# Two transformer layers on eight cores: four experts' rows spread by TensorE instead of by DMA, and a new order of work

## Chip, cores and metric

The kernel runs on all 8 cores of one Trainium2 chip. Each core takes one sequence of 512 tokens and does the whole computation for it; the cores exchange nothing. The metric is device time in microseconds of the slowest core.

## What is computed

Both layers take `x`, normalise it, and add `s * g` to it, where `s` is attention and `g` the SiLU of an expert layer. Everything is float32; D is 128, with 16 heads of 8.

```
x  = L0_attn_x                                  # per core 512 x 128
xn = layernorm(x)
s  = causal attention(xn), 16 heads, rotated q and k
e  = argmax(xn @ gate_w.T)                      # one of 8 experts
g  = silu(xn + expert_w[e] @ xn)
x  = x + s * g
xn = layernorm(x)
s  = attention(xn) with biases and a slope * distance per head, no mask
w  = softmax(xn @ Wg), the two largest kept and normalised   # 8 experts
g  = silu(sum_e w[e] * (relu(xn @ W1[e]) @ W2[e]))           # W1[e] 128x256, W2[e] 256x128
x  = x + s * g
```

## The kernel before

The 512 tokens are kept in two halves (`t` 0 and 1) of two blocks of 128. The heads lie in four groups (`g`) of four members (`m`). Layer 0's expert work goes over all tokens at once, layer 1's by halves.

The work is cut into steps with names, such as `("sel", l, n, g, t)`. `work()` lists for each step its engines, a duration that the planner supposes, what it needs, and a rank. `list_schedule()` plays these against each other and so fixes the order of every engine; the engines run their lists strictly in order and wait on semaphores. Ranks (`RANK`), supposed durations and the numbers of PSUM banks per kind of result (`MOST`) therefore decide what stands ahead of what. Where the planner sees TensorE idle for longer than `WARM_GAP`, it puts products on zeros there (`warm`, 384 columns, L687), whose results nobody reads. The names of the steps, in the order of a layer:

- `ln`, `xn`, `xnT`: statistics (VectorE, with a power on GpSimd), normalisation, and transposition on TensorE with a copy by ScalarE (L846). `proj`, `hi`, `lo`: q and k, split in a rounded part and the rest.
- `sel`: TensorE picks a group's rows of q or k, with 32 rows of the array (L723, L725). ScalarE places k at once with one copy per member, four in all (L890), or writes `k_rows`, which SP's queue then moves by four DMAs (`kz`). `zero`: ScalarE fills `k_heads` with zeros ahead of that, eight copies (L897); `ones` fills `v_ext` (L900).
- `s`: scores with queries on the partitions (L742), of which VectorE takes row maxima (L1120, L1123). `mx`, `mT`: GpSimd splits the maxima and TensorE turns them into the rows of q (`q_maxed`). `st`: transposed scores (L758), whose exponentials ScalarE writes to `probs` (L920). In layer 0 GpSimd masks them (L1207). `pv`: weighted values (L776), tiled in columns. `oc`, `oT`, `onT`, `wo`: copying, normalising, transposing and the output projection (L802).
- `gate`, `gate2`: small operations of VectorE that end in `weight` (tokens x 8). `ohT`: this is transposed to `ohT` (8 x tokens, copied by ScalarE, L906).
- `bc`: SP's queue stores `ohT` to DRAM and reads each expert's row back into all 128 partitions of `spread[e]` (L662). `xe`: GpSimd multiplies it with `xnT` in place (L1215). `y0`: in layer 0 TensorE sums over the eight experts (L818); `silu` is VectorE's addition and ScalarE's tanh (L953). In layer 1 `h` (L826) and `y1` (L835) are the two products per expert and per half of F, with ScalarE's relu between them.
- `gated` (L1161) and `res` (L1172): `s * g` and the residual. In layer 1 `ln` of a half needs `res` of that half.

## Time and profile before

| | |
|---|---|
| three runs | 184.00, 184.17, 184.44 us; median 184.17 |
| profiled execution | 184.57 us |
| its span on the slowest core (core 1) | 182.8 us; the others 179.5 to 182.6 |
| TensorE busy | 169.3 us (93%), the products on zeros included |
| ScalarE, VectorE, GpSimd busy | 118.7, 114.8, 45.4 us |

The span is the time from the first to the last instruction of a core. Busy time of TensorE contains all products, useful or not, and their ends are modelled. The clock granted to TensorE is either half or full; a number between them is a mean over a stretch.

### The profile page before, as it was taken

The page shows a single profiled execution, that of the slowest core. Times are in us where ns is not written, and L with a number is a line of the kernel's source. Part 1 is how long each engine was busy: PE and PEld are TensorE (multiplying, and loading weights), DVE is VectorE, ACT ScalarE, POOL GpSimd, SP SyncE. Part 2 cuts the span into 40 slices and gives each one's busy share as a digit, 9 for nine tenths or more (in the row PEclk, how much of TensorE's full clock was granted, in tenths as well). Part 3 has the DMA queues.
Part 4 walks back from the last instruction along what each step waited for, and adds up shares of the span by engine and source line. Part 5 has one row for each costly group of instructions (what it writes and reads, how often), then busy time and mean ns, then how long its engine had stood idle before and what let it go on. Part 6 is the DMA issues. An engine that isn't in the chain of part 4 may idle for free.

```text
span 182.8 us, 4053 instructions; the slowest of 8 cores (179.5 to 182.8 us)
## 1 busy us (share of the span) xinstructions
PE 169.3 (93%) x1260; PEld 128.9 (71%) x1260; DVE 114.8 (63%) x356; ACT 118.7 (65%) x257; POOL 45.4 (25%) x87
## 2 busy tenths in 40 slices
PE   7669869999999999898999899999999999999992
PEld 3358638958677667585567687897786889689751
DVE  7319756627998795636559678899392895006133
ACT  7993998795546708778177423892894829594921
POOL 5200000475973211420107503900000000004011
PEclk9969995559999999999999999999999999999998
DMA  6870008994000000000469349100000000000001
GB/s 162 204 267 4 2 7 242 135 379 167 0 5 2 0 0 4 0 4 15 104 90 145 84 25 170 42 0 0 4 2 4 0 0 4 0 0 4 0 5 57
DMA packets 6420, 10.68 MB, mean 58 GB/s; under 512 B 744, under 2 KB 4344, under 8 KB 6144
## 3 DMA queue, kind: packets, MB, share of 16 engines
q1 hardware_dynamic: 6256, 10.29, 24.1%
q8 instruction: 12, 0.20, 0.4%
q10 hardware_dynamic: 144, 0.13, 0.2%
q14 instruction: 8, 0.07, 0.1%
HBM read 9.20 MB, written 0.29 MB: 52 GB/s over the span
## 4 chain that ended last, share of the span: by engine, by line
PE 78%; ACT 11%; DVE 5%; issue 3%; POOL 1%; ACTq 0%; DVEq 0%
PE bank L758 15%; PE bank L742 15%; PE bank L776 13%; PE bank L835 8%; PE bank L826 5%; PE bank L818 4%; ACT k_heads L897 4%; PE bank L694 4%; ACT k_heads L890 3%; PE warm_ps L687 3%; PE bank L785 2%; DVE row_max L1123 2%; PE bank L750 2%; PE bank L704 2%; PE bank L723 1%
## 5 line engine op out<-in xcount | busy, mean ns | idle before, releaser
L920 ACT ACTIVATE probs<-bank 128x512 f32<-128x512 f32 (+1 forms) x112 | 55.5, 575 | 16.2 <-PE bank L758 11.9
L1123 DVE TENSOR_REDUCE row_max<-bank 128x1 f32<-128x512 f32 x64 | 40.2, 683 | 23.7 <-PE bank L742 23.4
L742 PE MATMUL bank<-k_heads,q_rows 128*128 128x512 f32 (+3 forms) x128 | 45.3, 425 | 2.2 <-ACT q_rows L874 1.7
L758 PE MATMUL bank<-q_maxed,k_heads 128*128 128x256 f32 x224 | 44.6, 314 | 0.0
L758 PEld LDWEIGHTS bank<-q_maxed,k_heads 128*128 128x128 f32 x224 | 35.4, 198 | 7.6 <-issue 4.9
L1120 DVE CUSTOM_DVE_ANT_0 bank<-bank,in_second_s 128x256 f32<-128x256 f32 (+1 forms) x64 | 29.6, 519 | 7.1 <-PE bank L742 7.1
L742 PEld LDWEIGHTS bank<-k_heads,q_rows 128*128 128x128 f32 x128 | 23.6, 210 | 6.4 <-issue 2.9
L776 PE MATMUL bank<-probs,v_ext 128*32 128x256 f32 (+1 forms) x448 | 25.8, 373 | 0.9 <-POOL probs L1207 0.8
L1198 POOL CAST max_part<-row_max 128x8 fp32r<-128x8 f32 x16 | 3.2, 198 | 91.0 <-DVE row_max L1123 54.3
L1215 POOL TENSOR_TENSOR spread<-xnT,spread 128x256 f32<-128x256 f32 (+1 forms) x24 | 21.3, 917 | 7.4 <-DMA spread<-expert_rows 7.4
L776 PEld LDWEIGHTS bank<-probs,v_ext 128*32 128x32 f32 x448 | 14.2, 111 | 10.4 <-POOL probs L1207 1.8
L835 PE MATMUL bank<-hid,in_w_s 128*128 128x256 f32 x64 | 18.6, 380 | 0.0
L687 PE MATMUL warm_ps<-warm_in 128*128 128x384 bf16 x76 | 17.3, 375 | 1.2 <-DVE warm_in L964 1.2
L890 ACT ACTIVATE k_heads<-bank,in_rows_s 32x256 fp32r<-32x256 f32 x36 | 16.8, 466 | 1.4 <-PE bank L725 0.6
L947 ACT ACTIVATE hid<-bank 128x256 f32<-128x256 f32 x32 | 12.1, 387 | 8.5 <-PE bank L835 6.6
L826 PE MATMUL bank<-spread,in_w_s 128*128 128x256 f32 x64 | 16.7, 380 | 0.0
L826 PEld LDWEIGHTS bank<-spread,in_w_s 128*128 128x128 f32 x64 | 11.7, 190 | 1.7 <-issue 0.3
L687 PEld LDWEIGHTS warm_ps<-warm_in 128*128 128x128 bf16 x76 | 7.9, 111 | 6.8 <-issue 2.4
L1207 POOL TENSOR_SCALAR_AFFINE_SELECT probs<-probs 128x512 f32<-128x512 f32 x16 | 9.8, 637 | 9.7 <-ACT probs L920 9.7
L835 PEld LDWEIGHTS bank<-hid,in_w_s 128*128 128x128 f32 x64 | 11.0, 189 | 1.1
L929 ACT COPY o_sb<-bank 128x256 f32<-128x256 f32 x16 | 6.0, 374 | 8.4 <-PE bank L776 8.2
L1128 DVE TENSOR_TENSOR q_maxed<-bank,q_rows 128x256 fp32r<-128x256 f32 x16 | 6.6, 419 | 5.5 <-PE bank L750 5.4
(122 smaller groups left out, 191.0 us busy)
## 6 DMA issues: line engine op xcount, KB each, us to landing
spread<-expert_rows SPq DMA_DIRECT2D x8, 256.0 KB, 6.1
in_w_s<-in_w SPq DMA_DIRECT2D x2, 1024.0 KB, 12.2
spread<-expert_rows SPq DMA_DIRECT2D x16, 128.0 KB, 6.4
in_second_s<-in_second SPq DMA_DIRECT2D x1, 645.5 KB, 10.0
in_rope_s<-in_rope SPq DMA_DIRECT2D x1, 512.0 KB, 6.9
in_expert_s<-in_expert SPq DMA_DIRECT2D x1, 512.0 KB, 10.9
k_heads<-k_rows SPq DMA_DIRECT2D x4, 128.0 KB, 2.7
k_heads<-k_rows SPq DMA_DIRECT2D x4, 96.0 KB, 2.8
```

What stands on the lines that cost most here:

```text
L687: pe.matmul(warm_ps[:, 0:WARM_COLUMNS], warm_in[:, 0:P], warm_in[:, 0:WARM_COLUMNS], start=True, stop=True)
L742: mm = pe.matmul(bank[:, c:c + n], q_rows[:, g, P * qb:P * qb + P], k_heads[:, g, m, 0:n], start=True, stop=True)
L758: mm = pe.matmul(bank[:, c:c + queries(t, q0)], k_heads[:, g, m, P * kb:P * kb + P], q_maxed[:, g, q0:HCOLS * (t + 1)], start=True, stop=True)
L776: mm = pe.matmul(bank[ROWS * m:ROWS * m + ROWS, HCOLS - n:HCOLS], v_ext[l][:, kb, MEMBERS * g + m, :], probs_of(l, g, t)[:, i, m, c:c + n] ...
L826: pe.matmul(bank[:, 0:HCOLS], col["w1"][:, c], spread[e][:, cols_of(t)], start=True, stop=True).then_inc(full, 1)
L835: pe.matmul(bank[:, 0:HCOLS], col["w2"][:, c], hid_of(t, e, f)[:], start=first, stop=last).then_inc(y1_step.sem, 1)
L890: ins = nc.scalar.activation(k_heads[rows, g, m, c], W.bank(step)[rows, c], ACT.Identity, bias=col["minus_rows"][rows])
L920: nc.scalar.activation(probs_of(l, g, t)[:, i, m, 0:n], W.bank(step)[:, 0:n], ACT.Exp, scale=1.0 / SQRT_DK)\
L947: nc.scalar.activation(hid_of(t, e, f)[:], W.bank(step)[:, 0:HCOLS], ACT.Relu).then_inc(W.free_sem(step), 1)
L1120: ins = dve.tensor_tensor_reduce(out=scores, in0=scores, in1=col["causal"][:, SEQ - n:SEQ], scale=1.0, scalar=LOWEST, op0=ALU.add, op1=ALU ...
L1123: ins = dve.tensor_reduce(most, scores, AX.X, ALU.max)
L1215: nc.gpsimd.tensor_tensor(spread[e][:, c], xnT[l][:, c], spread[e][:, c], ALU.mult).then_inc(xe_done.sem, 1)
```

## The change

In layer 1, first half of the tokens, the rows of experts 0 to 3 no longer go through DRAM. TensorE multiplies a column of the identity, repeated 128 times (8 x 128), with `ohT`, which puts expert e's row on all 128 partitions of a PSUM bank, and VectorE multiplies this bank with `xnT` into `spread[e]`. It is a product over 8 rows of the array and is planned as one tiled by rows, like `sel`. The other experts and the second half stay with `bc` and `xe`. Besides, all ranks, some supposed durations and the bank numbers of the planner are new; a step's rank now also counts the longest path of steps behind it; and the planner supposes that ScalarE is free for zero copies only from 2.7 us.

```diff
+NEAR = 4
+def spread_near(l, t, e):
+
+    return (l, t) == (1, 0) and e < NEAR
...
+ACT_FROM = 2.7
...
-            add(("zero", 0, g, i), RANK["zero"] + 2 * g + i, [], (ACT_E, 1.03))
+            add(("zero", 0, g, i), RANK["zero"] + 2 * g + i, [ACT_FROM], (ACT_E, 1.03))
...
+                if spread_near(l, t, e):
+                    add(("near", l, t, e), b + piece + RANK["near"] + RANK["near_each"] * e, [(("ohT", l, t), ACT_E), (("y0", 0, e), PE)],
+                        (PE, 0.43), (DVE, 0.42))
+                    continue
...
-    "xe": (1.53, -1.08), "xe_each": (-3.08, 104.64), "y0": (-0.63, 57.28), "h": (-2.63, -2.02),
+    "xe": (-53.43, 0.23), "xe_each": (-1.86, 99.26), "y0": (58.06, 19.09), "h": (-0.04, 69.67),
...
-                        (reader, each + (MEMBERS - 1) * (each - OVERLAP[reader]) if split else each), reader=r + soon)
+                        (reader, MEMBERS * each + OVERLAP[reader] if split else each), reader=r + soon)
...
+    return {task: (us, needs, rank - RANK["path"] * level[task]) for task, (us, needs, rank) in todo.items()}, freed
...
-MOST = {"S": 3, "T": 3, "W": 4, "O": 3, "Y": 2}
+MOST = {"S": 2, "T": 3, "W": 4, "O": 2, "Y": 4}
...
+                elif kind == "near":
+                    t, e = step[2:]
+                    pe.wait_ge(*W.emptied(("ohT", l, t)))
+                    W.take(pe, step)
+                    pe.matmul(bank[:, 0:HCOLS], ident[0:E, e:e + 1].to_broadcast([E, P]), ohT[l][:, cols_of(t)], start=True, stop=True)\
+                      .then_inc(full, 1)
                 elif kind == "h":
                     t, e, f = step[2:]
                     c = slice(F * e + P * f, F * e + P * f + P)
                     pe.wait_ge(loaded["w1"], 16)
-                    pe.wait_ge(*xe_done.at(("xe", 1, t, e)))
+                    pe.wait_ge(*(W.emptied(("near", 1, t, e)) if spread_near(l, t, e) else xe_done.at(("xe", 1, t, e))))
...
+                elif kind == "near":
+                    t, e = step[2:]
+                    c = cols_of(t)
+                    dve.wait_ge(*W.emptied(("xnT", l, t)))
+                    dve.wait_ge(*y0_step.at(("y0", 0, e)))
+                    dve.wait_ge(*W.filled(step))
+                    dve.tensor_tensor(spread[e][:, c], xnT[l][:, c], W.bank(step)[:, 0:HCOLS], ALU.mult).then_inc(W.free_sem(step), 1)
```

What the new order does is shown at three places. Line numbers of the changed kernel are its own, 30 to 43 higher for the same code.

ScalarE, at the start, before: zeros into `k_heads`, the two halves of `xnT`, then the `ones` of layer 1.

```order
L897 CAST k_heads<-warm_in 128x1024 x8
L846 COPY xnT<-bank 128x256 x2
L849 CAST pick<-in_rows_s 128x640
L900 ACTIVATE v_ext<-warm_in 128x2048
L855 CAST k_hi<-probs 128x256 x2
```

The same place in the changed kernel:

```order
L936 ACTIVATE v_ext<-warm_in 128x2048
L933 CAST k_heads<-warm_in 128x1024 x5
L882 COPY xnT<-bank 128x256
L933 CAST k_heads<-warm_in 128x1024
L882 COPY xnT<-bank 128x256
L885 CAST pick<-in_rows_s 128x640
L933 CAST k_heads<-warm_in 128x1024 x2
L891 CAST k_hi<-probs 128x256 x2
```

The ones and five zero copies now stand ahead of the first half's tokens, one zero copy between the halves, two behind.

TensorE, layer 0, from the transposition of the one-hot rows to the second group's scores, before: L712 is `ohT`, L687 the products on zeros, L742 scores, L750 `mT`.

```order
L712 MATMUL bank<-ident,weight 8x128 x4
L687 MATMUL warm_ps<-warm_in 128x384 x15
...
L687 MATMUL warm_ps<-warm_in 128x384 x2
L742 MATMUL bank<-k_heads,q_rows 128x256
L742 MATMUL bank<-k_heads,q_rows 128x128
L750 MATMUL bank<-identr,max_part 128x128 x2
```

The same place in the changed kernel, where L788 are the transposed scores of group 0:

```order
L717 MATMUL warm_ps<-warm_in 128x384 x8
L753 MATMUL bank<-q_hi,pick 128x256
L755 MATMUL bank<-q_lo,pick 128x256
L753 MATMUL bank<-q_hi,pick 128x256
L755 MATMUL bank<-q_lo,pick 128x256
L717 MATMUL warm_ps<-warm_in 128x384 x8
L780 MATMUL bank<-identr,max_part 128x128 x2
L717 MATMUL warm_ps<-warm_in 128x384 x3
L788 MATMUL bank<-q_maxed,k_heads 128x256
L788 MATMUL bank<-q_maxed,k_heads 128x128
```

The products on zeros stand in more and shorter blocks, and group 0's transposed scores now come ahead of group 1's scores. Further on, the first three of the eight `y0` products stand between the scores of group 2, and all eight ahead of `pv` of group 1; before, the first stood behind `pv` of group 0 and the last behind nearly all scores of the second half.

TensorE at the start of layer 1, before: L793 is `onT` of the second half of layer 0, L712 `ohT` of layer 1's first half, L802 the output projection `wo`, L684 layer 1's second half of `xnT`.

```order
L793 MATMUL bank<-ident,xn 128x128 x2
L712 MATMUL bank<-ident,weight 8x128 x2
L802 MATMUL bank<-in_second_s,o_heads 128x128 x2
L687 MATMUL warm_ps<-warm_in 128x384 x20
L684 MATMUL bank<-ident,xn 128x128 x2
L687 MATMUL warm_ps<-warm_in 128x384 x2
L694 MATMUL bank<-xnT,in_second_s 128x256
```

In the changed kernel L854 are the four `near`, L832 is `wo`, L862 `h`, L871 `y1`, L714 `xnT`:

```order
L823 MATMUL bank<-ident,xn 128x128 x2
L854 MATMUL bank<-ohT,ident 128x256 x4
L832 MATMUL bank<-in_second_s,o_heads 128x128 x2
L862 MATMUL bank<-spread,in_w_s 128x256 x3
L871 MATMUL bank<-hid,in_w_s 128x256 x3
L862 MATMUL bank<-spread,in_w_s 128x256 x3
L714 MATMUL bank<-ident,xn 128x128 x2
L871 MATMUL bank<-hid,in_w_s 128x256 x2
```

The twenty products on zeros are gone; the four spreads stand ahead of `wo`, and nine products of the experts between `wo` and `xnT`. On VectorE the four multiplications stand directly ahead of `gated` of that half.

## Rows read from the trace of the kernel before

**Rows 1.** The page, parts 1 and 2: TensorE, and its granted clock by slice.

```profile
PE 169.3 (93%) x1260; PEld 128.9 (71%) x1260; DVE 114.8 (63%) x356; ACT 118.7 (65%) x257; POOL 45.4 (25%) x87
...
PEclk9969995559999999999999999999999999999998
```

**Rows 2.** The page, first line: span of the slowest core, and of all.

```profile
span 182.8 us, 4053 instructions; the slowest of 8 cores (179.5 to 182.8 us)
```

**Rows 3.** ScalarE in order of time: start, us, instructions, idle before.

```profile
2.72 7.66 ACT L897 CAST k_heads<-warm_in 128x1024 fp32r<-128x1024 bf16 x8
...
10.29 0.63 ACT L846 COPY xnT<-bank 128x256 f32<-128x256 f32 x2
...
11.45 1.91 ACT L900 ACTIVATE v_ext<-warm_in 128x2048 f32<-128x2048 bf16 x1
...
14.59 0.40 ACT L855 CAST k_hi<-probs 128x256 fp32r<-128x256 f32 x1 [1.24 <-DVE probs L1071]
...
24.61 0.57 ACT L906 COPY ohT<-bank 8x512 f32<-8x512 f32 x1
...
25.21 1.90 ACT L890 ACTIVATE k_heads<-bank,in_rows_s 32x256 fp32r<-32x256 f32 x4
```

**Rows 4.** TensorE in order of time, first layer.

```profile
10.80 5.25 PE L694 MATMUL bank<-xnT,in_qk_s 128*128 128x256 f32 x16 [3.14 <-ACT xnT L846]
...
27.56 0.67 PE L742 MATMUL bank<-k_heads,q_rows 128*128 128x256 f32 x2 [1.66 <-ACT q_rows L874]
```

**Rows 5.** Stretches, core 1: length, busy per engine (instructions), clock, DMA, GB/s.

```profile
18.00:27.50 9.50, 7.39 (x54) 4.45 (x51) 5.95 (x32) 9.20 (x21) 0.42 (x2) 1.00 0.02 4
27.50:45.00 17.50, 17.44 (x104) 14.19 (x105) 10.53 (x57) 14.14 (x34) 7.60 (x14) 0.61 0.82 241
87.00:104.00 17.00, 15.49 (x92) 10.81 (x89) 11.87 (x35) 8.26 (x22) 6.32 (x9) 1.00 0.65 112
104.00:126.00 22.00, 22.00 (x121) 19.06 (x119) 18.70 (x31) 12.19 (x27) 7.16 (x16) 1.00 0.33 49
```

**Rows 6.** The same for core 3.

```profile
27.50:45.00 17.50, 16.10 (x128) 12.35 (x129) 12.40 (x65) 14.21 (x34) 9.71 (x17) 0.90 0.81 241
```

**Rows 7.** TensorE in order of time: the first expert-sum product of layer 0.

```profile
39.43 2.00 PE L818 MATMUL bank<-spread,in_expert_s 128*128 128x512 f32 x2
```

**Rows 8.** TensorE in order of time, start of layer 1.

```profile
86.85 3.41 PE L687 MATMUL warm_ps<-warm_in 128*128 128x384 bf16 x20
...
90.32 0.50 PE L684 MATMUL bank<-ident,xn 128*128 128x128 f32 x2
...
94.61 1.15 PE L687 MATMUL warm_ps<-warm_in 128*128 128x384 bf16 x6
...
103.52 0.38 PE L712 MATMUL bank<-ident,weight 128*8 128x128 f32 x2 [0.86 <-DVE weight L1017]
```

**Rows 9.** The chain that ended last: three expert products in a row.

```profile
107.87 1.29 PE bank L826 x6
```

**Rows 10.** VectorE in order of time: the gating of layer 0's second half.

```profile
87.12 0.42 DVE L1161 TENSOR_TENSOR in_expert_s<-bank,in_rope_s 128x256 f32<-128x256 f32 x1 [1.41 <-PE bank L802]
```

**Rows 11.** GpSimd's expert products and masks, and ScalarE's tanh, in time.

```profile
35.88 1.28 POOL L1215 TENSOR_TENSOR spread<-xnT,spread 128x512 f32<-128x512 f32 x1
...
44.68 1.22 POOL L1207 TENSOR_SCALAR_AFFINE_SELECT probs<-probs 128x512 f32<-128x512 f32 x2 [0.17 <-ACT probs L920]
...
51.21 2.53 POOL L1215 TENSOR_TENSOR spread<-xnT,spread 128x512 f32<-128x512 f32 x2
...
68.50 0.63 ACT L953 ACTIVATE in_rope_s<-in_rope_s 128x512 f32<-128x512 f32 x1 [5.12 <-DVE in_rope_s L1143]
```

**Rows 12.** The end: ScalarE's last exponentials, TensorE's last weighted values.

```profile
168.80 4.06 ACT L920 ACTIVATE probs<-bank 128x512 f32<-128x512 f32 x8 [1.26 <-PE bank L758]
...
172.45 3.66 PE L776 MATMUL bank<-probs,v_ext 128*32 128x256 f32 x64
```

**Rows 13.** TensorE in order of time: scores, transposed scores, weighted values.

```profile
136.89 0.64 PE L758 MATMUL bank<-q_maxed,k_heads 128*128 128x256 f32 x4
...
137.45 3.66 PE L776 MATMUL bank<-probs,v_ext 128*32 128x256 f32 x64
```

More of the change, by code:

```diff
@@ L114 @@
 SHARE_OP = 12
-WARM_GAP = 0.482
+WARM_GAP = 0.493
 WARM_COLUMNS = 384
 WARM_FROM, WARM_PRODUCT, COLD_PRODUCT = 1.2, 0.163, 0.3
-SLACK = {PE: 0.0, ACT_E: 0.15, DVE: 0.0, POOL: 0.18, SP: 0.0}
-STICK = 0.0
+SLACK = {PE: 0.027, ACT_E: 0.044, DVE: 0.031, POOL: 0.024, SP: 0.0}
+STICK = 0
 RANK = {
[5 rows of a table removed]
-    "y1": (0.83, 19.88), "hid": -17.31, "slopes": 80.33, "gating": (-86.82, 71.35), "tail": (42.12, 133.44),
-    "reader": (-64.97, 4.7), "piece": 46.18, "kz": 76.48, "later": 5.75, "zero": 78.69, "ones": (-148.68, 149.79),
[5 rows of a table added]
+    "y1": (-0.63, -3.67), "hid": -22.97, "slopes": 68.2, "gating": (-51.34, 77.15), "tail": (49.46, 258.55),
+    "reader": (-142.72, 46.4), "piece": 51.13, "kz": 68.81, "path": 55.06, "near": -1.72, "near_each": 1.21,
+    "later": -45.54, "zero": 106.59, "ones": (-160.76, 209.34),
 }
@@ L293, in work @@
             freed["wo", l, t] = ("gated", l, t), DVE
-    return todo, freed
+    users, left, level = {}, {}, {}
+    for task, (_, needs, _) in todo.items():
+        left.setdefault(task, 0)
+        for n in needs:
+            if isinstance(n, tuple):
+                users.setdefault(task, []).append(n)
+                left[n] = left.get(n, 0) + 1
+    ends = [task for task in todo if not left[task]]
+    while ends:
+        task = ends.pop()
+        below = level.get(task, 0.0) + todo[task][0]
+        level[task] = below
+        for n in users.get(task, []):
+            level[n] = max(level.get(n, 0.0), below)
+            left[n] -= 1
+            if not left[n]:
+                ends.append(n)
+    return {task: (us, needs, rank - RANK["path"] * level[task]) for task, (us, needs, rank) in todo.items()}, freed
 KIND = {"s": "S", "st": "T", "O": "O", "Y": "Y",
-        **{k: "W" for k in ("xnT", "proj", "gate", "v", "ohT", "sel", "mT", "oT", "onT", "wo", "h", "gT")}}
+        **{k: "W" for k in ("xnT", "proj", "gate", "v", "ohT", "sel", "mT", "oT", "onT", "wo", "h", "gT", "near")}}
 BANKS = 7
-MOST = {"S": 3, "T": 3, "W": 4, "O": 3, "Y": 2}
+MOST = {"S": 2, "T": 3, "W": 4, "O": 2, "Y": 4}
 def holder(step):
@@ L600, in two_layer_kernel @@
         gate_exp = sig(ACT_E, "gate_exp", ("gate2",))
[L601 removed]
+        spread_in = {(l, t, e): ctx.enter_context(nc.semaphore(f"spread_in{l}_{t}_{e}")) for l in LAYERS for t in PIECES[l] for e in range(E)
+                     if not spread_near(l, t, e)}
         heads_zeroed = sig(ACT_E, "heads_zeroed", ("zero",))
```

9 lines of the change are left out of this document (4 added, 5 removed), and 8 rows, old and new, of the table RANK.

## Prediction

> **What bounds the kernel now.** I read the page's busy shares first, then the clock, the stretches, and the rows where a stretch was not dense. TensorE is busy 169.3 us of the 182.8 us span [rows 1], but that holds products on zeros that only fill waits. The clock line shows two dips [rows 1]: one near 11 us, one from 27 to 41 us. The stretches [rows 5] show that from 104 to 126 us TensorE has no gap at all (22.00 of 22.00). There, and in most of the second layer, a saving on another engine is worth nothing. Time can be won in three places.
>
> First, the start. ScalarE copies zeros for 7.66 us, and only then the first transposed tokens at 10.29 [rows 3]; TensorE stood for 3.14 us and goes on at 10.80 [rows 4].
>
> Second, 18 to 45 us. ScalarE is busy 9.20 of 9.50 us up to 27.5 and TensorE 7.39 [rows 5]: the placement of the keys sets the pace. At 27.56 TensorE had stood for 1.66 us behind a copy of ScalarE [rows 4], and the granted clock then was 0.61 on average up to 45 us [rows 5]: mostly the lower of the two levels (1.2 of 2.4 GHz). Core 3 did the same program at 0.90 in that stretch [rows 6] and was through in 179.5 us against 182.8 [rows 2]. I take that as the price of the half clock here: up to 3.3 us, and no more than that, since ScalarE is busy 14.14 of the 17.5 us [rows 5].
>
> Third, the second layer's start. From 87 to 104 us TensorE is busy 15.49 of 17 us [rows 5], but 20 of its products at 86.85, two later and 6 at 94.61 are fill, about 0.165 us each (3.41 us for 20 rows) [rows 8]. It waits there for the second half's normalisation (transposed at 90.32 [rows 8]); the experts could run, but their rows come by DMA and are not there.
>
> **The start (gain 1.0).** ScalarE now runs the ones (1.91 us) and five zero copies before the first tokens, in place of eight. Eight took 7.57 us to the next start, 0.946 each [rows 3]. New: about 1.85 + 5 x 0.946 = 6.6, so the first half's copy starts 1.0 us earlier, at 9.3. The second half's copy has one more zero copy ahead of it and stays at 10.6 or so; but TensorE has three products of the first half to run by then. Today the ones fill 11.45 to 13.36, and the next ScalarE work came at 14.59 after 1.24 us of idling [rows 3]; the two last zero copies (1.9) fit the same hole. From there the chain (rotations, high parts, key placement) moves with the first product. Bounds: 0, if the second half's tokens decide, to 1.2. I take 1.0.
>
> **First layer, 18 to 45 us (gain 3.5 in all).** The order rows show fill spread in five blocks ahead of the first transposed scores, where before fifteen fills were followed by a few products and a stop of 1.66 us. Walking the new order with ScalarE's durations (1.90 us for a placement of four, 0.57 for the one-hot rows [rows 3]) I find no stop over about 0.9 us, so I expect the clock to hold its upper level for most of the stretch. Bounds 0 to 3.3 [rows 2, 6]; I take 2.0, since cores differ in when the clock falls. Second, the expert sum: its first product stood at 39.43 [rows 7], the other seven stood later, in a stretch where TensorE was already full, and ScalarE's tanh, which needs their sum, at 68.50 after 5.12 us of waiting [rows 11]. At the full clock one takes 0.86 us, twice the 256 columns of [rows 9]. Now three of them stand between the score products of the third group, and all eight before the first weighted values of group 1. The one-hot rows are copied at 24.61 now [rows 3]; in the new order one placement and one high part less (1.9 + 0.4) stand ahead of them, and with the start that is about 21.3. Hence the spread rows and GpSimd's products (1.28 us each, first at 35.88 [rows 11]) can begin some 3 to 6 us earlier, in GpSimd's idle time. What TensorE does while ScalarE still places keys, 3 x 0.86 = 2.6 us, it need not do later. Bounds 0 to 2.6; I take 1.5, because ScalarE (tanh, exponentials) then has its own backlog.
>
> **Second layer's start (gain 3.0).** Added: four spreads on TensorE. No such product is in the trace; the nearest rows are the expert products with the same 256 columns in f32, 0.43 us each [rows 9]; a selection with 32 rows in the reduced format costs half of that. I take 0.43, so 1.7 us in all (0.9 to 1.7). VectorE's four products cost 0.42 each, like the gating that reads a bank of the same shape [rows 10]. They stand ahead of that gating, on which the residual, the normalisation and the second half's tokens hang. Today: gating 87.12, transposition 90.32, so 3.2 us [rows 8, 10]. With TensorE's four spreads ahead of the output projection and VectorE's four ahead of the gating, the chain starts about 2.0 us late against the same point. What hides it: three expert products, three of the second matrix and three more (9 x 0.43 = 3.9 us) now stand between projection and transposition. If that cover were gone, the 2.0 would be paid in full.
> Removed: 28 fills (4.6 us) and 1.5 us of gaps. Left: one fill, and I allow 1.4 us of gaps. 6.1 - 1.7 - 1.4 = 3.0. Bounds: 0 to 4.4.
> The spread by DMA of these four experts (four issues on SP's queue, and GpSimd's four products) falls away. SP's queue is a little shorter for the other four, and for the keys of the second half behind it; this hides beside TensorE.
> Each change of TensorE's tiling costs a little: two transposed scores at 136.89 take 0.47, and the tiled products start at 137.45, 0.09 late [rows 13]. The Trainium skill, TensorEngine Tiling (Array Packing), section Key Properties, says that changing the tiling mode drains TensorE; the spreads bring two such changes. By the row that is 0.2 us more on this term, by a sum without the rule 0; the trace agrees in sign, and it lies inside the gaps allowed above.
>
> **Costs of the new order (2.0).** Score banks go from three to two and banks of weighted values from three to two. Where a score product follows a transposed score in turn (0.24 us each [rows 13]), VectorE must free a bank in that time; it is busy 18.70 of 22 us in a like stretch of the second layer [rows 5], so it has little to give, and with two banks a late maximum stops TensorE sooner. I take 1.0 (0 to 3). At the end, the last eight weighted products began at 172.45, when ScalarE was through with its eight exponentials of 4.06 us [rows 12]. Now only four stand behind the last transposed score, so TensorE waits for ScalarE about 1.0 us (0 to 1.5).
>
> **Sum.** 1.0 + 2.0 + 1.5 + 3.0 - 2.0 = 5.5 us. The profiled execution took 184.57 us for a span of 182.8; the median shown is 184.17, 0.4 less. So profiled 179.1, and **178.7** by the median. The span is that of the slowest core, core 1, one of those that stayed longest at half clock.
>
> **The rivals.**
> *The half clock stays.* Stops of 0.9 us may be enough on some core, and the slowest core sets the time; for it speaks that seven of eight cores fell today after one stop of 1.7 us. 178.7 + 2.0 and what else hangs on it, 0.5: 181.2. Chance 0.20.
> *The second half comes too late.* VectorE's spreads, sixteen small gate operations and two banks for scores push the second half back by more than the cover; against it stands 3.9 us of cover for 2.0 us. Term lost: 181.7. Chance 0.12.
> *The expert sum stops the first layer (slower).* Tanh now stands in ScalarE's queue ahead of the four exponentials of the last group of the first half, and three banks of transposed scores are then full. Today ScalarE waited 5.12 us for the sum before its tanh, with nothing urgent behind it, and GpSimd ended its last expert products at 51.21 + 2.53 = 53.7 [rows 11]. By my walk the sum is wanted at about 47. If GpSimd ended as late as today, TensorE would stop 6.7 us: 178.7 + 6.7 = 185.4. It decides from a lateness of 5.5 us on, so with GpSimd's end after 52.5. Against it: eight products are 10.2 us and six masks of 0.61 [rows 11] are 3.7, which from 30 us on, with small work between, ends near 46. Chance 0.09.
> *All goes well.* Clock held on every core (3.3), expert sum 2.6, second layer 4.0: 3.4 us more, 175.3. Chance 0.10.
>
> **How the numbers follow.** Forecast 0.49. The range reaches from the good case to the two milder rivals with a margin: 175.2 to 182.5. About 0.2% (0.4 us) is what a measurement of this kernel can tell from no change. Faster: forecast, clock rival, most of the second, good case: 0.88. Slower 0.09, same 0.03.
>
> **What would show it.** In the changed kernel's profile: TensorE's first product with tokens at 9.8; clock above 0.9 from 27.5 to 45 on most cores; last expert-sum product before 48; no block of 20 fills near 83; the spreads 0.43 apart; the second layer's first scores before 94 us, where the six fills at 94.61 stood ahead of them; a wait of about 1 us before the last weighted products. I am wrong if ScalarE waits long before tanh with exponentials behind it, or if TensorE waits for VectorE's maxima for more than 3 us in sum.

## The result, and the profile after

The changed kernel takes 181.91 us (median of four runs, 181.37 to 182.43) against 184.15; the ratio is 0.988, 95% interval 0.984 to 0.992. It is 2.2 us faster, where 5.5 was forecast. Some executions of a kernel have cores at a lower clock than its other executions and are longer for it; ratios leave them out, medians do not.

The page of the changed kernel, first line and parts 1 and 2, slowest core (core 5):

```profile
span 179.7 us, 4041 instructions; the slowest of 8 cores (175.8 to 179.7 us)
...
PE 168.9 (94%) x1254; PEld 126.4 (70%) x1254; DVE 115.4 (64%) x360; ACT 117.7 (66%) x257; POOL 42.4 (24%) x83
...
PEclk9969998599999999999789999999999999999999
```

The busy time is that of before to 0.4 us [rows 1]. The long dip of the clock from 27 us is short now; a new one has come in slices 20 and 21. All eight cores, span and mean granted clock:

```profile
core 0: 177.8 us, clock 0.980
core 1: 175.9 us, clock 0.990
core 2: 177.9 us, clock 0.981
core 3: 178.1 us, clock 0.971
core 4: 177.5 us, clock 0.975
core 5: 179.7 us, clock 0.962
core 6: 175.8 us, clock 0.989
core 7: 179.1 us, clock 0.971
```

The lower a core's clock, the longer its span, nearly throughout. The mean span fell from 181.4 to 177.7, by 3.6 us, the slowest by 3.1 and the time by 2.2. The cores differ in their stretches at half clock (those in the last microseconds left out). Before, all eight have one near 10 us (3.4 us long on six, 6.8 on two) and all eight one from 27 us or later (3.4 us on core 3, 10 on five cores, 13.7 on cores 1 and 7). In the changed kernel four cores (0, 2, 5 and 7) have the one near 10 us and two (3 and 5) the one from 27 us on, 6.8 us long. The rest is outside the span: the time is 1.8 us above the slowest span before, and 2.5 to 2.75 in the four runs of the changed kernel.

The start, ScalarE in order of time (columns as in [rows 3]), then TensorE:

```profile
2.73 1.91 ACT L936 ACTIVATE v_ext<-warm_in 128x2048 f32<-128x2048 bf16 x1
4.54 4.82 ACT L933 CAST k_heads<-warm_in 128x1024 fp32r<-128x1024 bf16 x5
9.26 0.36 ACT L882 COPY xnT<-bank 128x256 f32<-128x256 f32 x1
...
17.25 1.90 ACT L926 ACTIVATE k_heads<-bank,in_rows_s 32x256 fp32r<-32x256 f32 x4
```

```profile
9.77 1.62 PE L724 MATMUL bank<-xnT,in_qk_s 128*128 128x256 f32 x3 [2.32 <-ACT xnT L882]
...
26.83 0.91 PE L788 MATMUL bank<-q_maxed,k_heads 128*128 128x256 f32 x6 [1.35 <-DVE q_maxed L1164]
...
33.93 2.02 PE L848 MATMUL bank<-spread,in_expert_s 128*128 128x512 f32 x2
...
48.70 1.02 PE L848 MATMUL bank<-spread,in_expert_s 128*128 128x512 f32 x2
```

The first projection is 1.03 us earlier [rows 4]. TensorE still stands 2.32 us there, and 1.35 us at 26.83. The expert sum runs from 33.93 on, and its last products start from 48.70 on. ScalarE waits for it:

```profile
50.48 0.63 ACT L989 ACTIVATE in_rope_s<-in_rope_s 128x512 f32<-128x512 f32 x1 [5.61 <-DVE in_rope_s L1186]
51.02 1.62 ACT L956 ACTIVATE probs<-bank 128x384 f32<-128x384 f32 x4
```

Stretches, core 5 (columns as in [rows 5]); the last is VectorE at 18.47 of 22 us, as before:

```profile
18.00:27.50 9.50, 8.12 (x54) 5.42 (x52) 4.90 (x27) 9.18 (x21) 0.41 (x2) 1.00 0.12 32
27.50:45.00 17.50, 17.50 (x99) 12.61 (x97) 10.62 (x56) 13.19 (x31) 11.88 (x17) 0.80 0.77 226
83.00:91.00 8.00, 7.90 (x44) 5.81 (x38) 4.50 (x15) 3.76 (x11) 0.69 (x1) 0.80 0.33 72
104.00:126.00 22.00, 22.00 (x145) 18.64 (x144) 18.47 (x33) 14.30 (x31) 6.79 (x14) 1.00 0.23 57
```

In 83 to 91 us the clock is 0.80; the kernel before has 1.00 there:

```profile
83.00:91.00 8.00, 7.37 (x57) 4.45 (x57) 4.73 (x23) 3.85 (x11) 0.69 (x1) 1.00 0.32 68
```

Such a stretch at half clock, 3.4 us long and on core 4 6.8, stands between 83 and 91 us on all eight cores, right behind the spreads. (In another execution one core has a mean clock of 1.000 and a span of 174.4: there it has no such stretch.) TensorE there:

```profile
85.32 1.99 PE L854 MATMUL bank<-ohT,ident 8*128 8x256 f32 x8
87.24 0.77 PE L832 MATMUL bank<-in_second_s,o_heads 128*128 128x128 f32 x4
87.81 2.77 PE L862 MATMUL bank<-spread,in_w_s 128*128 128x256 f32 x6
90.37 1.86 PE L871 MATMUL bank<-hid,in_w_s 128*128 128x256 f32 x6
92.07 1.46 PE L862 MATMUL bank<-spread,in_w_s 128*128 128x256 f32 x6
93.36 0.38 PE L714 MATMUL bank<-ident,xn 128*128 128x128 f32 x2
...
100.40 0.79 PE L772 MATMUL bank<-k_heads,q_rows 128*128 128x512 f32 x2 [0.81 <-ACT k_heads L926]
```

Three expert products take 2.77 us at 87.81, and three others of the same shape 1.46 at 92.07. The tokens' transposition is at 93.36, 3.0 us later than before, and the first scores at 100.40 instead of 95.99. Behind that TensorE has hardly a gap until the end. VectorE at the same place, then ScalarE and TensorE at the end:

```profile
86.15 1.72 DVE L1172 TENSOR_TENSOR spread<-xnT,bank 128x256 f32<-128x256 f32 x4 [1.42 <-PE bank L854]
88.12 0.43 DVE L1204 TENSOR_TENSOR in_expert_s<-bank,in_rope_s 128x256 f32<-128x256 f32 x1 [0.25 <-PE bank L832]
```

```profile
167.92 4.03 ACT L956 ACTIVATE probs<-bank 128x512 f32<-128x512 f32 x8 [0.17 <-ACT o_sb L965]
```

```profile
171.00 2.07 PE L806 MATMUL bank<-probs,v_ext 128*32 128x256 f32 x32
```

TensorE's weighted products at the end wait 0.41 us for the exponentials. Two marks are read from TensorE's rows of every core below: **the end of layer 0** (the transposition `onT` of its second half) and the rest from there to the last instruction. On the slowest cores, before (core 1) and then changed (core 5):

```profile
85.43 0.41 PE L793 MATMUL bank<-ident,xn 128*128 128x128 f32 x2 [0.42 <-DVE xn L1138]
```

```profile
84.98 0.41 PE L823 MATMUL bank<-ident,xn 128*128 128x128 f32 x2
```

Means over eight cores: end of layer 0 84.6 before and 82.9 after, rest 96.8 before and 94.9 after. So each layer gave 1.7 to 1.9 us. On the slowest core it is 85.43 to 84.98 and 97.4 to 94.7: layer 0 gave 0.4, the rest 2.7.

### The profile page after: what moved, and what is told of

Same layout as the page of the kernel before. It is cut to its first block, busy times and chain, and to the rows that moved or that the text cites. A ratio compares the mean times of both kernels' runs of the same rounds, so it can differ in the third digit from the quotient of the medians.

```text
span 179.7 us, 4041 instructions; the slowest of 8 cores (175.8 to 179.7 us)
## 1 busy us (share of the span) xinstructions
PE 168.9 (94%) x1254; PEld 126.4 (70%) x1254; DVE 115.4 (64%) x360; ACT 117.7 (66%) x257; POOL 42.4 (24%) x83
## 4 chain that ended last, share of the span: by engine, by line
PE 78%; ACT 14%; issue 3%; POOL 1%; DVE 1%; ACTq 0%; DVEq 0%
PE bank L788 14%; PE bank L772 14%; PE bank L806 13%; PE bank L862 8%; PE bank L871 8%; PE bank L848 5%; ACT k_heads L926 4%; ACT probs L956 4%; PE bank L724 4%; ACT k_heads L933 3%; PE bank L815 2%; PE bank L753 2%; PE bank L780 2%; PE bank L734 2%; POOL probs L1250 1%
## 5 line engine op out<-in xcount | busy, mean ns | idle before, releaser
L772 PE MATMUL bank<-k_heads,q_rows 128*128 128x512 f32 (+3 forms) x128 | 51.0, 447 | 0.8 <-ACT k_heads L926 0.8
L1159 DVE TENSOR_REDUCE row_max<-bank 128x1 f32<-128x512 f32 x64 | 41.9, 687 | 8.2 <-PE bank L772 7.6
L788 PE MATMUL bank<-q_maxed,k_heads 128*128 128x256 f32 x224 | 42.1, 297 | 1.3 <-DVE q_maxed L1164 1.3
L788 PEld LDWEIGHTS bank<-q_maxed,k_heads 128*128 128x128 f32 x224 | 34.8, 189 | 7.4 <-DVE q_maxed L1164 2.4
L1156 DVE CUSTOM_DVE_ANT_0 bank<-bank,in_second_s 128x256 f32<-128x256 f32 (+2 forms) x64 | 30.1, 515 | 10.1 <-PE bank L772 10.0
L806 PE MATMUL bank<-probs,v_ext 128*32 128x256 f32 (+1 forms) x448 | 26.6, 368 | 0.9 <-POOL probs L1250 0.8
L1258 POOL TENSOR_TENSOR spread<-xnT,spread 128x256 f32<-128x256 f32 (+1 forms) x20 | 18.6, 951 | 13.7 <-DMA spread<-expert_rows 11.7
L806 PEld LDWEIGHTS bank<-probs,v_ext 128*32 128x32 f32 x448 | 12.4, 109 | 11.7 <-POOL probs L1250 3.6
L862 PE MATMUL bank<-spread,in_w_s 128*128 128x256 f32 x64 | 19.3, 405 | 0.0
L871 PE MATMUL bank<-hid,in_w_s 128*128 128x256 f32 x64 | 19.0, 392 | 0.0
L717 PE MATMUL warm_ps<-warm_in 128*128 128x384 bf16 x62 | 15.5, 386 | 1.2 <-DVE warm_in L1000 1.2
L862 PEld LDWEIGHTS bank<-spread,in_w_s 128*128 128x128 f32 x64 | 11.9, 202 | 1.5
L871 PEld LDWEIGHTS bank<-hid,in_w_s 128*128 128x128 f32 x64 | 11.2, 196 | 1.7 <-ACT hid L983 0.4
L717 PEld LDWEIGHTS warm_ps<-warm_in 128*128 128x128 bf16 x62 | 6.3, 113 | 6.3 <-issue 2.9
```

The costliest lines, as they stand in the source:

```text
L717: pe.matmul(warm_ps[:, 0:WARM_COLUMNS], warm_in[:, 0:P], warm_in[:, 0:WARM_COLUMNS], start=True, stop=True)
L772: mm = pe.matmul(bank[:, c:c + n], q_rows[:, g, P * qb:P * qb + P], k_heads[:, g, m, 0:n], start=True, stop=True)
L788: mm = pe.matmul(bank[:, c:c + queries(t, q0)], k_heads[:, g, m, P * kb:P * kb + P], q_maxed[:, g, q0:HCOLS * (t + 1)], start=True, stop=True)
L806: mm = pe.matmul(bank[ROWS * m:ROWS * m + ROWS, HCOLS - n:HCOLS], v_ext[l][:, kb, MEMBERS * g + m, :], probs_of(l, g, t)[:, i, m, c:c + n] ...
L862: pe.matmul(bank[:, 0:HCOLS], col["w1"][:, c], spread[e][:, cols_of(t)], start=True, stop=True).then_inc(full, 1)
L871: pe.matmul(bank[:, 0:HCOLS], col["w2"][:, c], hid_of(t, e, f)[:], start=first, stop=last).then_inc(y1_step.sem, 1)
```

## Experiments

Ratios are against the kernel before on the same chip, with 95% intervals.

### e1: the spread over 128 rows

```diff
-        ohT = [sb(f"ohT{l}", [E, SEQ]) for l in LAYERS]
+        ohT = [sb("ohT0", [E, SEQ]), sb("ohT1", [P, SEQ])]      # VectorE zeroes ohT1 at the start
-                    pe.matmul(bank[:, 0:HCOLS], ident[0:E, e:e + 1].to_broadcast([E, P]), ohT[l][:, cols_of(t)], ...)
+                    pe.matmul(bank[:, 0:HCOLS], ident[:, e:e + 1].to_broadcast([P, P]), ohT[l][:, cols_of(t)], ...)
```

> The changed kernel, but each spread is a product over all 128 rows of the array (a column of the identity over 128 rows, and one-hot rows padded with zeros to 128) in place of 8 rows; the order is the same. The changed kernel has a stretch at half clock of 3.4 us on every core between 83 and 91 us, right behind the spreads, that the kernel before does not have there. Theory A (the half clock comes from products that use few rows of the array): the stretch is gone on most cores, the products of the experts behind it take 0.43 us instead of 0.85, and the kernel takes about 180.3 us (1.6 us less than 181.9). Theory B (the clock falls for what stands ahead of the spreads, or not because of rows): the stretch stays and the time is 181.9, or 0.2 less, because the array's tiling no longer changes.

Measured: 179.57 us, 0.976 (0.973 to 0.979), 2.3 us under the changed kernel: theory A. The stretch at half clock is gone on all eight cores, and from the end of layer 0 it is 92.5 to 92.8 us instead of 94.5 to 94.8 (96.25 on core 4). Core 0, stretch and rows:

```profile
83.00:91.00 8.00, 8.00 (x43) 7.08 (x43) 4.01 (x13) 3.60 (x11) 0.70 (x1) 1.00 0.46 99
```

```profile
83.19 1.91 PE L855 MATMUL bank<-ohT,ident 128*128 128x256 f32 x8
84.94 0.61 PE L833 MATMUL bank<-in_second_s,o_heads 128*128 128x128 f32 x4
85.38 1.46 PE L863 MATMUL bank<-spread,in_w_s 128*128 128x256 f32 x6
```

The spreads take 1.91 us over 128 rows and 1.99 over 8. The Trainium skill, TensorE: Matmul & The Clock Gate, section "Why this matters for your kernels", says that a product over 32 rows takes the time of one over 128; by that rule few rows save nothing, and the trace agrees. The same page, section "What's actually happening", says that the clock follows how busy TensorE has lately been; here TensorE was busy 7.90 of 8.00 us in the changed kernel and the clock fell, while more rows at the same busy time held it. So busy time alone, as the profile shows it, does not tell these two kernels apart. Besides the number of rows, e1 changes the form of the products: those over 8 rows are planned as tiled by rows. Which of the two the clock answers to, no run separates.

e7 is one more execution of this kernel.

> The same kernel as e1_near128, one more look at its spans and clocks by core. Theory: the transposition that ends layer 0 (second half) starts at about 81.3 us on a core without any half clock ahead of it, at 82.9 after 3.4 us of it near 10 us, at 84.3 after 6.8 us near 10 us; from there to the end it is 92.7 us on every core.

Measured: end of layer 0 81.27 on the core without half clock (its span 173.8), 82.9 to 83.6 on four with 3.4 us of it near 10 us, 84.5 on two with 6.8, 84.95 on one with 3.4 near 10 us and 6.8 near 30, and 92.5 to 92.7 from there to the end on each of the eight.

### e2: six more products on zeros

Three ahead of the third `sel` of q, three ahead of the first spread.

> The changed kernel with six more products on zeros in TensorE's order near the start of layer 1: three ahead of the third selection of q, three ahead of the first spread. Each costs about 0.165 us where TensorE is not waiting, 1.0 us in all. Theory A (the stretch at half clock between 83 and 91 us costs some 1.7 us and comes because TensorE's work ahead of it is thin): the stretch is gone on most cores and the time is 181.2, lower by 0.7. Theory B (the stretch costs little since the chain through VectorE sets the second half's tokens): the time is 182.2 to 182.9, with the clock up or not.

Measured: 182.28 us, 0.989 (0.987 to 0.992). Five of eight cores still have the stretch; three (0, 3 and 4) hold the clock. From the end of layer 0 these three take 93.4 to 93.5 us and the five 95.1 to 95.2: the stretch costs 1.6 us. Core 0, with no stretch at all, has a span of 175.0, against 173.8 on the core of e7 that has none: the six products cost about 1.2 us. Theory B by the number: fills cost their time on every core and hold the clock on some only, and the slowest core sets the time.

### e15 and e9: both waits of the first layer filled

```diff
+fills(("proj", 0, "k", 0), 12)         # products on zeros put ahead of this step in TensorE's order
+fills(("st", 0, 0, 0, 0, 0), 7)
```

The edit is put on e1's kernel (e9) and on the changed kernel (e15).

> e1_near128 with 12 more products on zeros where TensorE waits 2.3 us for the first tokens, and 7 where it waits 1.35 us for the first maxima (26.8 us). Theory A (the stretch at half clock near 10 us delays the chain of the first layer): no core has a half clock near 10 us, the transposition that ends layer 0 starts at 81.3 us on every core, and with 92.7 us from there the spans are 174 and the time 176.5 to 177.5. Theory B (the first layer's time is set by ScalarE whatever the clock): 179.2 to 179.9, as e1_near128.

> The changed kernel (spreads over 8 rows) with the 12 and 7 products on zeros of e9_fills_both_waits. Theory A (the rows of the spread alone bring the half clock between 83 and 91 us): that stretch is there on every core and nothing else is at half clock, and the time is that of e9, 176.1, plus 1.9: 178.0. Theory B (with TensorE kept busy earlier the clock holds): 176.1 to 176.6.

Measured: e9 176.09 us, 0.956 (0.955 to 0.958), every core within 0.5 us and at full clock up to its last microseconds:

```profile
core 0: 174.2 us, clock 1.000
core 1: 174.1 us, clock 1.000
...
core 6: 173.8 us, clock 0.995
```

e15 177.81 us, 0.966 (0.964 to 0.969). In its profiled execution five cores have the stretch at half clock near 84 us and spans of 175.8 to 177.5; three have none and 174.2 or 174.3. From the end of layer 0 it is 94.5 to 94.7 us on the four with 3.4 us of it, 96.2 on core 6 with 6.8, and 92.9 or 93.0 without. Core 0:

```profile
83.00:91.00 8.00, 8.00 (x33) 6.60 (x32) 3.46 (x12) 2.57 (x7) 1.42 (x2) 0.79 0.61 117
```

So 3.4 us at half clock there cost 1.7 us, by the cores of this one execution and by the time (177.81 - 176.09), and 8 rows bring it on some cores, not on all: theory A holds for the number, not for every core. In e9 the end of layer 0 is at 81.3 on every core, 1.6 us earlier than on e1's cores with 3.4 us of half clock near 10 us (82.9). e9 is the fastest kernel of this study, 5.8 us under the changed one.

### e10: the first wait alone filled

> e1_near128 with the 12 products on zeros at the first wait only. Theory A (a half clock in the stretch from 27 us costs nothing, since ScalarE sets the pace there): the same time as e9_fills_both_waits within 0.3 us, with some cores at half clock from 28 to 36 us. Theory C (that stretch costs up to 3.3 us where a core has it, as the prediction took it): 0.5 to 2 us above e9_fills_both_waits, and the cores that have it are the slowest.

Measured: 178.54 us (176.09 to 179.58), 0.965 (0.961 to 0.970), which is 1.6 above e9 by the ratio. Cores 0, 3 and 6 of its profile, clock in the last column but two; spans 173.8, 176.1, 177.7:

```profile
27.50:40.00 12.50, 12.24 (x82) 8.87 (x82) 8.88 (x50) 10.48 (x26) 9.35 (x15) 1.00 0.84 253
```

```profile
27.50:40.00 12.50, 12.50 (x70) 8.92 (x70) 7.49 (x42) 9.03 (x23) 9.03 (x12) 0.73 0.91 297
```

```profile
27.50:40.00 12.50, 12.50 (x58) 8.48 (x57) 6.54 (x38) 7.89 (x19) 6.21 (x10) 0.59 0.80 248
```

Theory C: in the new order 6.8 us of the stretch cost 2.3 us (core 3) and 10.2 us cost 3.9 (core 6). A span of 176.0 or 176.1 is the longest of three more executions; one of 177.6 or more occurs in two of the six, so the 3.9 rests on these.

### e4, e8 and e14: the old order with the new start, and with filled waits

```diff
+ORDER[ACT_E][:11] = [ones, zero x5, xnT 0, zero, xnT 1, zero x2]        # e4
+fills(("proj", 0, "k", 0), 16)                                          # e8 and e14
+fills(("s", 0, 0, 4, 0), 9)                                             # e14
```

> The kernel before with one edit in ScalarE's order: the ones and five zero copies ahead of the first tokens, one zero copy between the halves, two behind, as in the changed kernel. Theory A (the start is worth what TensorE's first product gains, term 1.0): TensorE goes on at 9.8 instead of 10.8 and the kernel takes 183.1 to 183.3. Theory B (the us is lost again, since ScalarE's work and the half clock of the next 30 us set the pace): first product at 9.8 all the same, but 183.9 to 184.3.

> The kernel before with one edit: sixteen more products on zeros in TensorE's order where it waits 3.14 us for the first tokens, ahead of the first projection. In the profile of before seven of eight cores are at half clock from some time near 10 us, for 3.4 to 6.8 us. Theory A (this first stretch at half clock delays the chain of projections, rotations and key placement, and is what the first layer pays for; the longer one from 27 us is nearly free): the first stretch is gone, the second stays 10 us long, and the time is 182.3 to 182.7. Theory B (only the long stretch from 27 to 41 us costs, up to 3.3 us, as the prediction took it): no change, 183.9 to 184.3, as long as that stretch stays.

> The kernel before with 16 more products on zeros at TensorE's wait for the first tokens and 9 at its wait of 1.66 us near 27.5 us. No core should be at half clock in the first layer. Theory A (in the old order the half clock from 27 us is nearly hidden behind ScalarE): 180.6 to 181.3, at most 1.2 us under e8_start_fills_old's 181.85. Theory B (it costs what the prediction took, 2 us or more): 179.9 or less. Whatever comes out is the old order at full clock; against e9_fills_both_waits' 176.1 it gives what order and spread bring together.

Measured: e4 183.10 us, 0.993 (0.991 to 0.995), theory A: the start brings 1.1. e8 181.85 us, 0.987 (0.984 to 0.989), 0.45 under theory A: filling one wait of the kernel before brings 2.3, as much as the whole change. No core is at half clock near 10 us any more, where in the kernel before all eight (not seven) were; and no core has 13.7 us of the later stretch, where cores 1 and 7 had. The 2.3 us hold both. e14 181.30 us, 0.984 (0.982 to 0.986): 0.55 less again. e8's core 0 and core 3, with spans of 178.9 and 177.6:

```profile
27.50:40.00 12.50, 12.50 (x74) 10.49 (x73) 7.68 (x46) 11.08 (x26) 6.01 (x10) 0.61 0.95 279
```

```profile
27.50:40.00 12.50, 11.46 (x85) 9.25 (x83) 8.84 (x50) 11.99 (x29) 6.69 (x11) 0.86 0.97 279
```

e14's three cores at full clock (0, 5 and 1) have 177.3, 177.4 and 178.5, and end layer 0 at 80.9, 81.1 and 81.5. e8's six cores with 10.2 us at half clock end it at 82.1 to 82.5, its two with 3.4 us at 81.4. So in the old order 10.2 us of the stretch cost 0.6 to 1.6 us, and 3.4 us at most 0.5. e14's other five cores still lose the clock near 31 us, behind a further wait of TensorE of 0.88 us for ScalarE's `k_heads`; the time is theory A's, but not its full clock.

The stretch of 13.7 us is dearer. Of the kernel before's cores with 3.4 us near 10 us, core 3 (3.4 us later on) ends layer 0 at 83.2, cores 2, 4 and 5 (10 us) at 83.9 to 84.1, cores 1 and 7 (13.7 us) at 85.4 and 85.5. ScalarE's share fits a price that the order sets: it is busy 11.08 of 12.5 us on e8's core 0 and 7.89 on e10's core 6. That ScalarE's work hides the clock in the one and not in the other is argued from this.

### e11: tanh behind the exponentials

```diff
+moved(ACT_E, ("silu", 0, 0), ahead_of=("oc", 0, 1, 0))
```

> e1_near128 with one step moved in ScalarE's order: layer 0's tanh stands behind the four exponentials of the last group of the first half instead of ahead of them; in the changed kernel ScalarE waits 5.6 us for the expert sum there. Theory A (that wait stops the exponentials, then TensorE's banks, and eats the gain of the first layer): 0.5 to 2 us less than e1_near128's 179.57, and the end of layer 0 comes earlier by as much. Theory B (nothing hangs on those exponentials; the first layer is set by the sum of ScalarE's and VectorE's work): within 0.3 us of e1_near128.

Measured: 182.45 us, 0.990 (0.989 to 0.992), 2.9 slower than e1: both theories missed. The end of layer 0 comes at 85.1 to 86.8. ScalarE, core 5:

```profile
48.96 1.64 ACT L967 ACTIVATE probs<-bank 128x384 f32<-128x384 f32 x4 [6.12 <-PE bank L815]
50.62 0.63 ACT L1000 ACTIVATE in_rope_s<-in_rope_s 128x512 f32<-128x512 f32 x1
```

The exponentials now stand first and wait 6.12 us themselves, for the weighted values of group 1 (L815), which free the buffer and stand behind all eight expert-sum products in TensorE's order. So in this kernel the sum's place in TensorE's order holds ScalarE, with tanh first or last. TensorE (core 0) now waits for `q_maxed` twice, 3.6 us in all, instead of once for 1.3. A core with 3.4 us of half clock near 10 us and no more ends layer 0 at 85.1 (core 5), 2.2 later than in e1; four others have 3.4 us more of it from 54 us on and end it at 86.6 to 86.8.

### e13, e5, e6, e3: the spread in the old order

```diff
-<20 products on zeros> xnT 1 1 <2> proj ... sel q <6> s 1 0 0 0
+near x4, h x4, xnT 1 1, h, proj ... sel q, y1 x3, s 1 0 0 0             # e5; e6 and e13 with 128 rows
```

This is TensorE's order in short, not code.

> As e6_spread_by_hand_128 (the kernel before with four spreads over 128 rows and eight expert products moved up by hand), but every PSUM bank up to the spreads is the one of before; in e5 and e6 all banks were given out anew, and their first layer ended up to 1 us later. Theory A (the spread by itself gains nothing in the old order, because behind it VectorE's row maxima set the pace and TensorE's freed time is not used): 183.6 to 184.6, and 96 to 97.5 us from the transposition that ends layer 0 to the end. Theory B (it gains the 3.4 us of the eight moved products, and only the banks hid that in e6): 180.7 to 181.5 and 93.5 us.

> The kernel before with the spread of four experts put in by hand and nothing else moved: in TensorE's order the 28 products on zeros around the second half's tokens of layer 1 give way to the four spreads (8 rows, behind the output projection), five first products of the experts and three second ones, which are taken out of their later places; ScalarE's and VectorE's steps for them move along, the four rows by DMA and GpSimd's four products are gone. The start, the first layer and all other orders are those of before. Theory A (the spread frees TensorE's later, dense stretch of the eight moved products, 8 x 0.43 = 3.4 us, and the half clock behind 8-row products takes 1.7 of it): 182.0 to 182.9. Theory B (the second layer's term of 3.0 us holds in full): 180.9 to 181.4. Theory C (what the spread brings is nothing by itself, and the gain of the changed kernel comes from its other edits): 183.8 or more.

> As e5_spread_by_hand, with the spreads as products over 128 rows of the array, padded with zeros, in place of 8 rows. Theory A (8-row products bring the half clock): 1.7 to 2.3 us less than e5_spread_by_hand, near 180.7, and no half clock between 83 and 95 us on any core. Against it: the same time as e5_spread_by_hand.

Measured: e13 182.62 us, 0.991 (0.989 to 0.993); from the end of layer 0 95.2 us on each core, 1.6 less than before. Between the theories: the spread by itself brings 1.6 of the 3.4 us that it frees. e5 and e6, whose banks were all given out anew, took 188.37 (1.023, 1.021 to 1.025) and 185.34 (1.006, 1.005 to 1.008), e5 at theory C's 183.8 or more, e6 above all that was expected; e6 against e13 is that alone, 2.7 us. e5 against e6 is the rows alone, 3.0 us where 1.7 to 2.3 was expected: in e5 cores 2, 3 and 7 carry 6.8 us at half clock behind the spreads, transpose at 94.2 to 94.8 instead of 88.8 to 91.4, and have spans of 186.3 to 186.7 instead of 180.5 to 183.1. In e6 no core has it. The stretch from 104 to 126 us, e13 and then e9 (VectorE is the third number):

```profile
104.00:126.00 22.00, 21.90 (x144) 18.63 (x147) 19.57 (x34) 11.78 (x26) 7.18 (x16) 1.00 0.19 49
```

```profile
104.00:126.00 22.00, 22.00 (x192) 17.95 (x194) 15.52 (x27) 16.74 (x36) 8.27 (x16) 1.00 0.21 45
```

In the old order with the spread VectorE is busy 19.57 of 22 us (core 4), in e9 15.52 (core 5), and TensorE looks dense in both. That TensorE's freed time in e13 waits behind VectorE is argued from this, not shown.

> The kernel before with the spread of four experts alone: old ranks, old durations, old bank numbers, old start. All engines' orders are those of before up to the start of layer 1; there the four spreads and eight expert products take the place of twenty products on zeros, in all 64 fills instead of 76. Theory A (the spread is what gains, as its term of 3.0 us in the sum says): 181.2 to 182.2, and the difference between this kernel and the changed one is what the rest of the change brings. Theory B (the spread by itself is eaten by the clock and by VectorE's four products on the chain): 183.5 to 184.6. The profile tells which: a half clock near 85 to 91 us, and the start of the second half's transposition (90.32 before).

Measured: 195.83 us, 1.064 (1.062 to 1.067). With the old ranks the planner puts all 32 products of the first half's experts ahead of the scores, which start at 107.04 or later instead of 95.99: an expert row that is early fills TensorE with work that nobody waits for. That is 5 us by cores 5 and 6 (101.7 and 101.8 us from the end of layer 0, where before has 96.8); on the other six 6.8 us at half clock behind the 8-row spreads add 3 us or more.

### e12 and e16: the new order without the spread

> The changed kernel's orders without the spread by TensorE: the four experts' rows go through DRAM and GpSimd again as in the kernel before, the sixteen expert products that stood ahead of the second layer's first scores are shared out among the later places of such products, and 28 products on zeros stand in their stead. Theory A (the gain of the second layer comes from its new order, and the spread adds little): 180 to 182 us, with no half clock near 87 us since there is no 8-row product; from the transposition that ends layer 0 to the end 94 us or less. Theory B (the spread carries the gain): 97 us from that transposition to the end, as in the kernel before, and 183.5 us or more.

> The changed kernel with no spread by TensorE (all rows through DRAM and GpSimd), the fills of e9_fills_both_waits, and twelve of the second layer's ranks changed so that the planner finds an order (it finds none with the changed kernel's own). The first layer is nearly that of the changed kernel. Theory A (the gain of the second layer is its order, the spread adds little): 176 to 177.5. Theory B (the spread is what makes that order possible): 178.5 or more. It is one order of many, so only a time near e9's would show that the spread is not needed; a longer one speaks for B and does not prove it.

Measured: e12 193.69 us, 1.055 (1.051 to 1.059). Its banks were all given out anew too, layer 0 ends at 86.6 to 90.0, so it says nothing on the spread. e16 180.85 us, 0.978 (0.975 to 0.982), at full clock, 4.1 above e9 by the ratio, theory B; from the end of layer 0 it is 94.9 to 95.1 us on seven cores against 92.5 to 93.0, and layer 0 ends 0.9 later. It speaks for the spread being part of what the new order needs; it is one order of many.

## Why the prediction missed, step by step

By its own steps, with the measured term beside each:

- **Start, 1.0.** Right: TensorE goes on at 9.77, and e4 measured 1.1.
- **First layer, half clock avoided, 2.0.** This step failed. It took the 3.3 us between core 3 and core 1 [rows 2, 6] as the price of the long stretch. Only 2.2 of them stand at the end of layer 0 (83.24 against 85.43), for 13.7 us at half clock against 3.4; the other 1.1 come later, where both cores hold the full clock almost to the end. A stretch of 10 us costs 0.6 to 1.6 in the old order (e8, e14). The dip near 11 us, which the text named and never priced, was dearer for its length: 3.4 us of it cost 1.6 us (e1 against e9); that this is because the projections behind it lie on the chain is argued from their order. The sign came true on six of eight cores, which hold the clock from 27.5 to 45 us. But the slowest core still has 6.8 us there (0.80) and 3.4 near 10 us. Against full clock (end of layer 0 at 80.9 to 81.5 in e14, 81.3 in e9) half clock cost the mean core 3.1 to 3.7 us before and 1.6 after, and the slowest 3.9 to 4.5 before and 3.7 after. So the mean core won 1.5 to 2.1, an estimate by which the 2.0 is about right, in good part from the dip that was not in the sum; the core that sets the time won 0.2 to 0.8.
- **First layer, expert sum filled in, 1.5.** Failed as well. At full clock the old order ends layer 0 at 80.9 to 81.5 without the new start (e14, three cores), the new order at 81.3 with it (e9): start and sum, 2.5 in the forecast, together gained between -0.4 and 0.2 us. If the start's 1.1, measured with half clock around it (e4), holds there too, the rest of the new first layer is 0.9 to 1.5 us longer; no run shows that split. TensorE's products were moved into waits, but all eight stand ahead of `pv` of group 1, and the exponentials of group 3 wait for that (e11). The prediction's own sign of error, ScalarE waiting before tanh with exponentials behind, is there (5.61 us). That the sum's place costs the time, and not the other ranks and banks of the new order, is likely and not shown: no run moves the sum alone.
- **Second layer's start, 3.0, and costs, -2.0.** At full clock the rest from the end of layer 0 fell from 96.3 to 97.0 (e14) to 92.5 to 93.0 (e9), about 4 us, where the two terms sum to 1.0. The spread in the old order brings 1.6 (e13), and one new order without it 1.2 to 2.1 (e16 against e14); together they bring more than either. The costs came small: TensorE waits for `q_maxed` once, 1.3 us, and for nothing else on the way of the maxima; and the last weighted products start at 171.00 right behind the last transposed score, with 0.41 us of waiting inside instead of 1.0. Four spreads at 0.48 to 0.50 each on TensorE and 0.43 on VectorE are near the 0.43 and 0.42 assumed. One sign missed: the first scores, forecast before 94 us, came at 100.40, and at 94.64 in e9.
- **What the step on the spread missed, -1.9.** Behind 8-row products the clock fell on every core, 1.7 us by e15 against e9, 1.9 by the rest of a core (94.6 against 92.7). The prediction put the change of tiling at 0.2 us and the effect on the clock at nothing.
- **The difference between mean and slowest core, -0.5, and outside the span, -0.9.** The prediction took the gain of a typical core for the gain of the slowest. The clock falls on other cores in each execution (in [rows 6] core 3 was the lucky one), and the time is that of the slowest.

1.7 (layer 0, start included) and 1.9 (the rest) less 0.5 and 0.9 make the 2.2 us. For the start and the first layer 4.5 was forecast, for the second layer 1.0. That the time still lies between 175.2 and 182.5 is partly luck: the second layer gave more than forecast where the first gave less.

Of the rivals, *the half clock stays* (181.2) is what happened: it stayed on the slowest core and came anew elsewhere. *The second half comes too late* is nearest by its number (181.7), and the lateness is seen: from the end of layer 0 to the second half's transposition it is 8.4 us instead of 4.9, of which 2.1 are the clock (6.3 in e9). But its price is not: the kernels of e1 and e9, with 1.4 us of it left, have the shortest way from the end of layer 0 to the end (92.5 to 93.0 us). *The expert sum stops the first layer* did not come: it was to decide from an end of GpSimd's products at 52.5 on, and they end at 47.8 (the row below); TensorE never waits for them.

```profile
46.52 1.29 POOL L1258 TENSOR_TENSOR spread<-xnT,spread 128x512 f32<-128x512 f32 x1
```

Open: why the time exceeds the slowest span by 2.0 to 3.3 us in the changed kernel, e1, e2, e7 and e11, and by 1.7 to 1.9 in before, e3, e5, e6, e8, e9, e12 and e13 to e16 (e10 has 1.8 to 1.9 in four executions, 2.3 and 2.7 in two; e4 2.1 in one of six). Those with the larger figure have the new first layer and half clock in it, but e12 has both and 1.7; the rows looked at do not show where the time goes.

## What to carry to other kernels

Price a stretch at half clock by what hangs on TensorE under it, and on the slowest core: 10 us of it cost 0.6 to 1.6 us in one order and 3.9 in the other, 3.4 us of it on a chain of projections cost 1.6. Look for the wait of TensorE ahead of each such stretch and fill it with products on zeros; that alone was worth as much as this whole change. Where TensorE does not wait they cost their time: six of them about 1.2 us in e2. When a small product is put on TensorE, give it all 128 rows if the operands can be padded, and look at the clock of the next microseconds on every core.

## What the runs showed of the hardware

- Four products over 8 rows, 256 columns, float32, took 1.99 us, and over 128 rows 1.91 us. Behind the first the granted clock fell to the lower level (1.2 GHz) on eight of eight cores, in e3 on six, in e2 and e15 on five, in e5 on three; behind the second on none of eight in e1, e6, e7, e9, e10, e11 and e13.
- The clock fell at places where TensorE had waited: after 2.3 and 3.1 us near 7 to 10 us, and after 1.35 and 1.66 us near 26 us, on some cores and not on others in the same execution. With the waits filled, it held in e9 on all eight; in e14 it still fell on five, near 31 us, behind a wait of 0.88 us. Between those waits stand products over 32 rows (`sel`), and no run changed them: whether they have a part in the stretch from 27 us is not known.
- 10.2 us at half clock near 30 us cost 0.6 to 1.6 us in one order (six cores of e8 against e14) and 3.9 in the other (e10, core 6 against core 0), at clocks of 0.61 and 0.59.
- Which PSUM banks a fixed order used was worth 2.7 us (e6 against e13).
